# Last group of a recommendation tower: second layer with swapped operands, score by one VectorE instruction

### What is the reference?

```python
e = jnp.stack([tbl_0[ids[:, 0]], ..., tbl_31[ids[:, 31]]], axis=1)        # 1024 x 32 x 16
xk = e
for W in (W0, W1, W2):                                                   # each to 64 units
    xk = relu(einsum('bmd,bhd,mhk->bkd', e, xk, W))
    outs.append(sum(xk, axis=2))
z = concatenate(outs, axis=1)                                            # 1024 x 192
h = concatenate([z, dense_ctx], axis=1)                                  # 1024 x 208
h = maximum(h @ W_top1 + b_top1, 0.0)                                    # 1024 x 512
h = maximum(h @ W_top2 + b_top2, 0.0)                                    # 1024 x 256
y = h @ W_top3                                                           # 1024 x 1
```

### What does the change do?

For the last group alone, the second tower layer takes the rectified first layer as the stationary operand and streams the weights, so that its result is 128 samples (partitions) by 256 outputs in one bank. The bias of that layer is put into the bank ahead of it by a matmul of one row of ones with the bias row. One VectorE instruction reads the bank, takes the maximum with zero, multiplies by the third layer's weights (broadcast to all partitions at the start) and sums along the row: one score in each partition. The last 128 scores are stored from there, 4 bytes from each of 128 partitions; the other 896 are stored by a transfer of their own before. There are two more loads at the start (1 KB and 128 KB), a memset, and one matmul less among those that only keep TensorE busy.

```diff
--- before.py
+++ after.py
@@ -37,7 +37,7 @@
 OLAST = PAIRS // 2 - 1
 
 
-def cin_tower(nc, ids, table, pick, spread, back, w0_ab, w0_diag, w1, w2, dense, wt1, bt1, wt2, bt2, wt3, out):
+def cin_tower(nc, ids, table, pick, spread, back, w0_ab, w0_diag, w1, w2, dense, wt1, bt1, wt2, bt2, wt3, bt2_row, wt3_row, out):
 
 
 
@@ -84,6 +84,11 @@
         bt1_sb = sb("bt1_sb", [P, MLP1 // P])
         bt2_sb = sb("bt2_sb", [P, MLP2 // P])
         feat = sb("feat", [P, 2, GROUP])
+        bt2_row_sb = sb("bt2_row_sb", [1, MLP2])
+        wt3_rows_sb = sb("wt3_rows_sb", [P, MLP2])
+        ones_row = sb("ones_row", [1, GROUP])
+        weighed_last = sb("weighed_last", [GROUP, MLP2])
+        score_last = sb("score_last", [GROUP, 1])
         dense_last = sb("dense_last", [P, GROUP])
         h1 = sb("h1", [P, MLP1 // P, GROUP])
         h2 = sb("h2", [P, MLP2 // P, GROUP])
@@ -113,7 +118,7 @@
         h2_acc = mlp[:, 0:MLP2 // P * GROUP].rearrange("p (m g) -> p m g", m=MLP2 // P)
         score_acc = mlp[0:1, MLP2 // P * GROUP:MLP2 // P * GROUP + GROUP]
         h1_last = [bank[:, 0:GROUP] for bank in sums]
-        h2_last = [acc[n][:, 0:GROUP] for n in range(2)]
+        h2_last = acc[0][:, 0:MLP2]
 
         ids_first = sem("ids_first")
         ids_in = sem("ids_in")
@@ -160,6 +165,7 @@
         h2_ready = sem("h2_ready")
         score_done = sem("score_done")
         score_ready = sem("score_ready")
+        ones_set = sem("ones_set")
         out_stored = sem("out_stored")
         h1_parts = sem("h1_parts")
         h1_odd = sem("h1_odd")
@@ -388,9 +394,10 @@
                     sp.dma_start(feat[UNITS * n:UNITS * n + UNITS, 0, rows],
                                  zt[UNITS * c:UNITS * c + UNITS, PAIRS - 2 + n:PAIRS + n, n, :]).then_inc(feat_in, 16)
             sp.wait_ge(mlp_free, OLAST + 1)
+            sp.dma_start(out[:, 0:BATCH - GROUP], score[:, 0:BATCH - GROUP]).then_inc(out_stored, 16)
             sp.wait_ge(score_ready, 1)
-            sp.dma_start(out, score[:]).then_inc(out_stored, 16)
-            sp.wait_ge(out_stored, 16)
+            sp.dma_start(out[:, BATCH - GROUP:BATCH].rearrange("o r -> r o"), score_last[:]).then_inc(out_stored, 16)
+            sp.wait_ge(out_stored, 32)
 
         @block.scalar
         def _(act):
@@ -520,6 +527,8 @@
             act.dma_start(wt3_sb[:], wt3).then_inc(mlp_in, 16)
             act.dma_start(bt1_sb[:], bt1).then_inc(mlp_in, 16)
             act.dma_start(bt2_sb[:], bt2).then_inc(mlp_in, 16)
+            act.dma_start(bt2_row_sb[:], bt2_row).then_inc(mlp_in, 16)
+            act.dma_start(wt3_rows_sb[:], wt3_row.to_broadcast([P, MLP2])).then_inc(mlp_in, 16)
 
             for c in range(2):
                 act.dma_start(dense_last[UNITS:UNITS + DIM, GROUP // 2 * c:GROUP // 2 * c + GROUP // 2],
@@ -540,7 +549,7 @@
             squares_of(0, HALVED + 1, (1,))
             relu0(0, HALVED + 1)
             relu1(0, HALVED)
-            act.wait_ge(mlp_in, 16 * 8)
+            act.wait_ge(mlp_in, 16 * 10)
 
             def both_layers(i, n):
                 p = pair(i, n)[0]
@@ -588,12 +597,6 @@
             for m in range(0, MLP1 // P, 2):
                 act.wait_ge(h1_parts, m + 1)
                 nc.scalar.activation(h1[:, m, :], h1_last[m], ACT.Relu, bias=bt1_sb[:, m:m + 1]).then_inc(h1_ready, 1)
-            for m in range(MLP2 // P):
-                act.wait_ge(h2_parts, m + 1)
-                nc.scalar.activation(h2[:, m, :], h2_last[m], ACT.Relu, bias=bt2_sb[:, m:m + 1]).then_inc(h2_ready, 1)
-            act.wait_ge(score_done, PAIRS // 2)
-            nc.scalar.copy(score[:, BATCH - GROUP:BATCH].rearrange("o (p c r) -> o c p r", p=2, c=2),
-                           score_acc.rearrange("o (c p r) -> o c p r", p=2, c=2)).then_inc(score_ready, 1)
 
         @block.vector
         def _(dve):
@@ -673,6 +676,7 @@
                                     ids_sb[:, 0:1].to_broadcast([P, BATCH // QUADS - JS]),
                                     ALU.add).then_inc(rows_ready, 1)
             dve.wait_ge(w0_in, 16 * 3)
+            nc.vector.memset(ones_row[:], 1.0).then_inc(ones_set, 1)
             nc.vector.memset(w0_own[:], 0.0).then_inc(w0_step, 1)
             nc.vector.tensor_tensor(w0_in_sb[:, 0, :], w0_in_sb[:, 0, :], w0_in_sb[:, 1, :], ALU.add).then_inc(w0_step, 1)
             dve.wait_ge(w0_step, 2)
@@ -726,6 +730,10 @@
                 nc.vector.tensor_scalar(h1[:, m, :], h1_last[m], bt1_sb[:, m:m + 1], 0.0, ALU.add,
                                         ALU.max).then_inc(h1_odd, 1)
 
+            dve.wait_ge(h2_parts, 1)
+            nc.vector.scalar_tensor_tensor(weighed_last[:], h2_last, 0.0, wt3_rows_sb[:], ALU.max, ALU.mult,
+                                           accum_out=score_last[:]).then_inc(score_ready, 1)
+
         @block.tensor
         def _(pe):
             ones = pick_sb[:].bitcast(BF16)
@@ -953,23 +961,20 @@
                                               zt[UNITS * c:UNITS * c + UNITS, PAIRS:PAIRS + 2, 2, :], start=False,
                                               stop=(c == 1))
                         mm.then_inc(h1_parts if c else z2_left, 1)
-                pe.wait_ge(relued[0], PAIRS)
-                pe.wait_ge(relued[1], PAIRS)
                 for k in range(MLP1 // P):
                     if k % 2 == 0:
                         pe.wait_ge(h1_ready, MLP1 // P * OLAST + k // 2 + 1)
                     else:
                         pe.wait_ge(h1_odd, k // 2 + 1)
-                    for m in range(MLP2 // P):
-                        mm = nc.tensor.matmul(h2_last[m], wt2_sb[:, k, P * m:P * m + P], h1[:, k, :],
-                                              start=(k == 0), stop=(k == MLP1 // P - 1))
-                        if k == MLP1 // P - 1:
-                            mm.then_inc(h2_parts, 1)
-                for k in range(MLP2 // P):
-                    pe.wait_ge(h2_ready, MLP2 // P * OLAST + k + 1)
-                    mm = nc.tensor.matmul(score_acc, wt3_sb[:, k:k + 1], h2[:, k, :], start=(k == 0),
-                                          stop=(k == MLP2 // P - 1))
-                mm.then_inc(score_done, 1)
+                    mm = nc.tensor.matmul(h2_last, h1[:, k, :], wt2_sb[:, k, :], start=False,
+                                          stop=(k == MLP1 // P - 1))
+                mm.then_inc(h2_parts, 1)
+
+            def last_bias2():
+
+                pe.wait_ge(relued[0], PAIRS)
+                pe.wait_ge(ones_set, 1)
+                nc.tensor.matmul(h2_last, ones_row[:], bt2_row_sb[:], start=True, stop=False)
 
             pe.wait_ge(pick_in, 16)
             warm_up(WARM_UP)
@@ -1039,7 +1044,7 @@
             layer1(0, HALVED, {}, {0: (0, 1, 2, 3, 4)})
             sums_at = {1: (0,), 3: (1,)}
             layer0_at = {2: (0,), 4: (1,), 5: (2,), 6: (3,), 7: (4,)}
-            pe.wait_ge(mlp_in, 16 * 8)
+            pe.wait_ge(mlp_in, 16 * 10)
 
             def both_layers(i, n):
                 layer1(i, n, sums_at, layer0_at)
@@ -1068,7 +1073,8 @@
                 contract(first2(last), t, w2_sb, acc[2], halves=(t == TS - 1))
                 if t == 2:
                     last_z01()
-            stay_warm(4)
+            last_bias2()
+            stay_warm(3)
             mlp_last()
 
 
@@ -1115,6 +1121,8 @@
         "wt2": x["W_top2"],
         "bt2": x["b_top2"].reshape(MLP2 // P, P).T,
         "wt3": x["W_top3"].reshape(MLP2 // P, P).T,
+        "bt2_row": x["b_top2"].reshape(1, MLP2),
+        "wt3_row": x["W_top3"].reshape(1, MLP2),
     }
     arrays = {k: np.ascontiguousarray(v) for k, v in arrays.items()}
     nc = bacc.Bacc("TRN2", target_bir_lowering=False, num_devices=1)
@@ -1123,4 +1131,7 @@
     out = nc.dram_tensor("out_score", (1, BATCH), F32, kind="ExternalOutput").ap()
     cin_tower(nc, *args, out)
     got = run_bass_kernel_spmd(nc, [{f"in_{k}": v for k, v in arrays.items()}], core_ids=[0]).results[0]["out_score"]
+
+    last = got[:, BATCH - GROUP:].reshape(2, 2, 32).transpose(1, 0, 2).reshape(1, GROUP)
+    got = np.concatenate([got[:, :BATCH - GROUP], last], axis=1)
     return got.reshape(PAIRS, 2, 2, 2, JS // 2).transpose(0, 2, 4, 1, 3).reshape(BATCH, 1)
```

### What does the profiler show before the change?

One profiled execution on the slowest core, in us unless ns is written; L12 is line 12 of the kernel. 1 busy time (PEld: TensorE's weight loads), 2 busy tenths in 40 slices (PEclk: granted clock), 3 DMA queues, 4 the chain that ended last, 5 costly groups with the idle time before them and its releaser, 6 DMA issues.

```text
span 626.2 us, 10793 instructions
## 1 busy us (share of the span) xinstructions
PE 610.4 (97%) x3793; PEld 262.5 (42%) x3796; DVE 587.1 (94%) x286; ACT 203.2 (32%) x1089; POOL 433.7 (69%) x262
## 2 busy tenths in 40 slices
PE   6899999999999999999999999999999999999998
PEld 2555656553333333433433333333333333343433
DVE  1589999999999999999999999999999999999994
ACT  1303020312142524234252423425242342515551
POOL 5778788888888888888888888888888870000000
DMA  6547457758748193754819267290936639092300
GB/s 198 163 135 198 137 133 245 201 120 275 219 126 294 23 312 97 209 211 105 313 17 328 86 181 245 84 326 11 313 113 188 232 78 338 9 304 100 72 14 0
DMA packets 60575, 105.76 MB, mean 169 GB/s; under 512 B 16241, under 2 KB 27873, under 8 KB 60530
## 3 DMA queue, kind: packets, MB, share of 16 engines
q1 hardware_dynamic: 34914, 73.21, 34.5%
q10 hardware_dynamic: 17424, 29.87, 16.4%
q0 software_dynamic: 8192, 2.11, 3.3%
HBM read 72.42 MB, written 2.10 MB: 119 GB/s over the span
## 4 chain that ended last, share of the span: by engine, by line
PE 90%; DVE 3%; DMA 2%; issue 2%; POOL 1%; ACT 1%; SPq 0%; DVEq 0%
PE banks L876 58%; PE banks L849 9%; PE banks L764 9%; PE banks L745 5%; DVE prod L615 3%; PE banks L895 2%; PE banks L887 2%; PE banks L775 2%; POOL emb L246 1%; PE banks L813 1%; DMA xrep<-x_scratch 1%; PE banks L902 1%; ACT squares L407 0%; DMA ids_sb<-in_ids 0%; DMA x_scratch<-emb 0%
## 5 line engine op out<-in xcount | busy, mean ns | idle before, releaser
L246 POOL DMA_INDIRECT emb<-in_table,rows_sb x256 | 433.2, 1692 | 77.9 <-issue 77.7
L603 DVE TENSOR_TENSOR prod<-xrep,yrep 128x2048 f32<-128x2048 f32 x207 | 457.3, 2281 | 4.7 <-PE banks L876 2.4
L876 PE MATMUL banks<-prod,w_sb 128*64 128x512 f32 x1664 | 377.4, 595 | 1.5 <-ACT y_all L475 0.8
L876 PEld LDWEIGHTS banks<-prod,w_sb 128*64 128x64 f32 x1664 | 114.8, 137 | 220.5 <-issue 204.1
L491 ACT ACTIVATE pieces_out<-y_all 128x16 f32<-128x16 f32 x448 | 89.2, 207 | 27.4 <-DVE prod L603 18.5
L849 PE MATMUL banks<-prod,w_sb 128*64 128x256 f32 x768 | 86.9, 381 | 3.0 <-DVE prod L615 2.1
L407 ACT ACTIVATE squares<-banks 128x1024 f32<-128x1024 f32 x60 | 58.2, 1024 | 93.8 <-PE banks L745 93.8
L491 ACT ACTIVATION_READ_ACCUMULATOR pieces_out<-y_all (+1 forms) x448 | 86.1, 193 | 0.0
L615 DVE TENSOR_TENSOR prod<-xrep,banks 128x2048 f32<-128x2048 f32 x28 | 61.9, 2277 | 11.0 <-DMA xrep<-x_scratch 11.0
L849 PEld LDWEIGHTS banks<-prod,w_sb 128*64 128x64 f32 x768 | 53.8, 137 | 35.3 <-issue 7.6
L764 PE MATMUL banks<-squares,w_sb 128*64 128x512 f32 (+1 forms) x272 | 63.6, 569 | 0.2 <-ACT squares L417 0.2
(11 more groups left out here) (54 smaller groups left out, 128.3 us busy)
## 6 DMA issues: line engine op xcount, KB each, us to landing
xrep<-x_scratch SPq DMA_DIRECT2D x112, 512.0 KB, 6.9
yrep<-y_all ACTq DMA_DIRECT2D x102, 256.0 KB
xrep<-x_scratch SPq DMA_DIRECT2D x32, 256.0 KB, 4.3
emb<-in_table,rows_sb POOLq DMA_INDIRECT x256, 4.3
yrep<-y_all SPq DMA_DIRECT2D x14, 128.0 KB, 2.9
x_scratch<-emb SPq DMA_DIRECT2D x52, 32.0 KB
w_sb<-in_w ACTq DMA_DIRECT2D x2, 512.0 KB, 6.9
yrep<-y_all ACTq DMA_DIRECT2D x6, 128.0 KB, 3.8
```

The costliest lines, as they stand in the source:

```text
L246: nc.gpsimd.indirect_dma_start(emb[slot][:, j * DIM:j * DIM + DIM], None, table, bass.IndirectOffsetOnAxis(ap=rows_sb[:, JS * p + j:JS * p ...
L603: nc.vector.tensor_tensor(prod[t % RING][:], xr[:, t:t + 1, :].to_broadcast([P, SS, COLS]), yr[:], ALU.mult).then_inc(prod_ready, 1)
L876: mm = nc.tensor.matmul(to[UNITS * c:UNITS * c + UNITS, :], w[:, t, s, :], prod[t % RING][:, s, HALF * c:HALF * c + HALF], start=(t == 0 a ...
```

### What were the times without the change?

| | |
|---|---|
| Time, median of 3 runs | 629.45 us (629.07 to 630.38) |
| Profiled execution, its own time | 628.26 us |
| Span of its trace | 626.2 us |
| TensorE busy | 610.4 us (97%) |
| VectorE busy | 587.1 us (94%) |
| ScalarE busy | 203.2 us (32%) |
| Chain that ended last | TensorE 90%, VectorE 3%, DMA 2%, issue 2% |
| DMA rate in the first of 40 slices | 198 GB/s |
| TensorE's granted clock | 1.00, full speed |

### What did the forecast say?

The prediction took the end as a chain where every step waits for the one before. Its terms, -0.96 (tail) + 0.5 (store) + 0.1 (start) = -0.36 us, gave 629.1 us, range 628.2 to 630.2.

### Did it help?

The edit cost 1.0% of the run time.

| | before | after |
|---|---|---|
| Time, median | 629.21 us (627.97 to 630.38, 6 runs) | 635.18 us (633.61 to 638.18, 6 runs) |
| Ratio to before | | 1.010, 95% interval 1.0086 to 1.0115 |
| Profiled execution, its own time | 628.26 us | 634.76 us |
| Span of its trace | 626.2 us | 632.2 us |
| Busy TensorE, VectorE, ScalarE | 610.4, 587.1, 203.2 us | 610.5, 587.9, 202.1 us |

The kernel became 1.0% slower. The engines do the same work in the same time; what is new is waiting.

The account below looks back on a forecast made before the run.

Parts of the forecast that it names:

- worst case: At the kernel's start and end: slow issue, later landing and lost start together, +1.4 us, 630.9 us; slower by over 0.2% 0.09.
- One term of its sum: At the kernel's end: the new store of 4 bytes from each of 128 partitions, taken as 0.5 us more.
- the landing of the new store: At the kernel's end: 0.5 us more than the old store's 1.63 us; 0.93 us more by a 128-partition store of 2.56 us.
- way to slower: Store and start: issue 0.8 us more, landing 0.93 us later, start losing 0.66 us; sum +1.4 us, 630.9 us.
- a slow issue of 1.05 us: At the last store: its many small rows issued in 1.05 us like those of a bias load, 0.8 us more.
- The instructions between the second layer and the store: In the tail: 1.42 us of ScalarE and third-layer work replaced by one VectorE instruction, taking off 0.96 us.
- The VectorE instruction, with the read of its accumulator: Between second layer and store: one instruction over 128x256, estimated at 0.46 us with accumulator and two hand-overs.
- The bias matmul: Before the wait for the last sums: takes the place of a warming matmul and costs nothing.
- What is cut from the tail: Behind the last contraction, the last 3 us of 629: nothing overlaps, so any cut comes off the end in full.
- The second layer: In the last group's tail: streams as many columns as before, so its 1.81 us stay.
- The two loads more and the memset: At the start: 128 KB more are 0.66 us at 198 GB/s; ScalarE has slack, so 0.1 us was taken.

### Why was the prediction wrong?

The prediction said 629.1 us, within the noise of the kernel before; measured were 635.18 us, 1.0% slower. Its range and its worst case (630.9 us) missed as well. One term of its sum was put at 0.5 us and came to 6.5.

**The cause of the outcome.** The last 128 scores are stored as 128 writes of 4 bytes into neighbouring places of DRAM, and the program ends only when the signal has come that they are complete ("confirmed", below). The wait for that is 7.3 us, where that for the old store of one 4 KB row was 1.0 us; from issue to end the store takes 8.1 us instead of 1.63. The kernel before with nothing but this store put in took 635.58 us (ratio 1.0107, 1.0079 to 1.0135). The changed kernel with nothing but this store replaced by 128 floats from one partition took 627.93 us (ratio 0.999, 0.9969 to 1.0011), with a wait of 0.8 us.

**What makes the store slow is that the writes lie close together.** The waits of the variants of the changed kernel, each with its last store as the only difference and each read from one trace:

| store | wait for it |
|---|---|
| 128 x 4 bytes, 4 bytes apart, into the output | 7.3 us |
| the same into a scratch tensor | 7.1 us |
| 32 x 4 bytes, 4 bytes apart | 2.8 us |
| 128 x 4 bytes, 32 bytes apart | 1.1 us |
| 128 x 4 bytes, 64 bytes apart | 1.1 us |
| 128 x 4 bytes, 512 bytes apart | 1.1 us |
| 128 x 64 bytes without gaps | 1.1 us |
| 1 x 512 bytes from one partition | 0.8 us |

Count and size of the writes are the same in the first row and in those with distances of 32 bytes and more, so neither is the reason by itself; the target tensor is none either. The time goes up with the number of close writes, (7.3 - 2.8) / 96 = 0.047 us for each between 32 and 128 of them. This fits close writes that are done one after the other, all in one row and not piece by piece of 64 bytes side by side, for then 32 would have waited as long as 128. The delay lies behind the DMA engines: with 4 bytes between the writes as with 32, 64 or 512, no packet is left 1.1 us after the issue began, and after that it is 7.0 us to the end of the program with the close writes and 0.7 to 0.8 with the others. What happens in these 7.0 us no trace shows. That each write is a read, a change and a write back of a small piece of memory is an explanation that no run tested, and whether it matters which DMA engines the neighbouring writes come from stays open too.

**The step that failed: the landing of the new store.** It was put at +0.5 us, with +0.93 us as the bound, from an earlier store of 128 rows that took 2.56 us. Measured: +6.5 us. That store was like the new one in the number of partitions and unlike it in where its rows end: they are 512 bytes long, and the kernel before has no store of pieces shorter than 32 bytes next to each other into DRAM, so none of its rows could bound the new one. The prediction's way to slower did name the many small rows and a later landing, but took 0.93 us for it, and added a slow issue of 1.05 us; the issue took 0.37.

The Trainium skill ("DMA: Bandwidth & Descriptors", section "Specifications") states that below 512 bytes a DMA engine does a read-modify-write. Taken as a rule for the time of a single store, it would make every store of short rows slow. The runs agree only in part: 128 writes of 4 bytes were confirmed in 1.1 us as soon as they stood 32 bytes apart, and 128 of 64 bytes without a gap in 1.1 us too. The penalty that cost 1% here came from writes closer than 32 bytes.

**The steps that held.** The instructions between the second layer and the store were to shrink by 0.96 us; they shrank by 0.93 (from 1.42 to 0.49 us). The VectorE instruction, with the read of its accumulator, took 0.44 of the 0.49 us; the prediction had 0.46 for it and the hand-overs. The bias matmul shows no cost: the matmuls behind it start 0.14 us after the last sums are there (619.90 to 620.04 us), as they did before (619.50 to 619.65). What is cut from the tail comes off the end: with the last scores stored as one row from one partition, the stretch from the second layer to the end was 4.0 us, against 4.9 before.

**A small miss.** The second layer was to stay at 1.81 us in the chain and takes 2.01. Not its columns changed: in the old form the chain leaves it after 14 of its 16 records, because the first bank is complete and ScalarE can start, while the second bank is still being filled. With one bank of 256 outputs VectorE has to wait for all 8:

```profile
621.61 2.01 PE banks L969 x8
```

**The start.** The two loads more and the memset were put at +0.1 us. The chain of the changed kernel reaches the second layer 0.30 us later; but its very first transfer, which is issued ahead of all new ones, already took 2.95 us instead of 2.68. And with only the last store changed, to one row, the same chain was 0.43 us ahead of the kernel before (620.88 against 621.31 us), with all the loads in it. The traces of the changed kernel and its variants, alike up to there, reach the second layer anywhere from 620.88 to 623.74 us, so a cost of the loads of 0.1 us can be neither seen nor ruled out.

**TensorE's clock** is granted lower in the last slice of the changed kernel, where the engine has run out of work. Windows of its trace (us, busy us of PE, PEld, DVE, ACT and POOL, granted clock, DMA share, GB/s):

```profile
618.60:623.60 5.00, 5.00 (x31) 3.41 (x29) 1.45 (x4) 1.28 (x4) 0.00 (x0) 1.00 0.00 0
623.60:632.20 8.60, 0.01 (x1) 0.00 (x0) 0.43 (x2) 0.00 (x0) 0.00 (x0) 0.80 0.01 0
```

It is the full 2.4 GHz (1.00) as long as there are matmuls, and still from 626 to 628 us; from 629 us to the end it is 0.50, that is 1.2 GHz. TensorE has had no matmul to do since 623.6 us, everything waits for the store, and the fall costs nothing.

### What carries over to other kernels?

A result that ends as one value in each partition isn't finished: moving it to DRAM as 128 neighbouring 4-byte writes took 8.1 us here, five times the store of one row, and at the end of a kernel nothing hides it. When a layer's operands are swapped to save instructions, put the form of the store that follows into the sum, and bound it by a row that resembles it in where its writes fall, not only in how many they are. If a column must be stored directly, a place that leaves 32 bytes for each value brought the wait from about 7 to 1.1 us here, in a scratch tensor; this gives another layout of the output, which the reader of it has to undo. Bringing the scores into one row first was not timed: the rest of the change was worth 0.9 us with a row that lay ready in one partition, and what it takes to make such a row comes off that.

### What did the runs show of the hardware?

- Writes of 4 bytes into neighbouring places of DRAM: 7.1 to 7.3 us of waiting for 128, 2.8 us for 32; the same 128 at distances of 32, 64 or 512 bytes 1.1 us.
- The DMA engines' own share of it is small: all 144 packets were through 1.1 us after the issue began, as in the quick variants, and 7.0 us passed behind them against 0.7 to 0.8. The cost of such a store isn't seen in the busy time of the DMA engines but in the wait for it.
- The issue of a store from 128 partitions took 0.35 to 0.37 us, from 32 partitions 0.33 us, from one 0.24 to 0.25 us.
- With no matmul after 623.6 us, TensorE's granted clock was still 1.00 from 627 to 628 us and 0.50 from 629 us on.
